# One-off steps of a Sinkhorn chain moved from VectorE to GpSimd, and one load moved from ScalarE's queue to SyncE's

## The edit

The four loads of the second adapters' table go from ScalarE's queue, where they stood behind a wait for slot 1's loads, to SyncE's queue, right behind slot 1's loads and ahead of the store of `tab_av`. Nine one-off steps of each chain go from VectorE to GpSimd, in a new function `k_special` that GpSimd calls at the end of each tick. The product of the two softmaxes moves from tick 105 to tick 10. The step that turns the logits into `zz` stays on VectorE and moves from tick 1 to tick 2.

```diff
--- before.py
+++ after.py
@@ -321,6 +321,9 @@
             sp.dma_start(gate[:, 0:1], bass.AP(io["gate"].tensor, 0, [[0, P], [1, 1]])
                          ).then_inc(in_h, 16)
             load_a(1)
+            for k in range(4):
+                sp.dma_start(a2_tab[:, 2048 * k:2048 * k + 2048],
+                             io["a2c"][:, 2048 * k:2048 * k + 2048]).then_inc(in_a2, 16)
             sp.wait_ge(avt_made, 2)
             sp.dma_start(tab_av, a1t).then_inc(av_out, 16)
             load_a(2)
@@ -685,12 +688,6 @@
             act.dma_start(wct, io["wct"]).then_inc(in_w, 16)
             act.dma_start(wbr.rearrange("p (k c) -> p k c", k=2),
                           io["w_branch"].rearrange("(k p) c -> p k c", p=P)).then_inc(in_w, 16)
-            act.wait_ge(b_in[1], 256)
-            for n in range(2, 4):
-                act.wait_ge(x_in[n], 16)
-            for k in range(4):
-                act.dma_start(a2_tab[:, 2048 * k:2048 * k + 2048],
-                              io["a2c"][:, 2048 * k:2048 * k + 2048]).then_inc(in_a2, 16)
 
             def c_table():
                 tab_ci = tab_c.rearrange("(p i) c -> p (i c)", p=P)
@@ -1098,25 +1095,14 @@
             def tick_first(slot, c, m):
 
                 p0 = c * CP
-                if m == 1:
-                    dve.wait_ge(k_a[c], 2)
-                    dve.tensor_tensor(z24[c], lg_all[:, p0:p0 + CP, :],
-                                      bc(rstd[c], 2, [P, CP, 24]), ALU.mult).then_inc(k_v[c], 1)
-                    dve.wait_ge(in_h, 64)
-                    dve.wait_ge(k_v[c], 1)
-                    dve.tensor_tensor(z24[c], z24[c], bc(base24[:, :], 1, [P, CP, 24]), ALU.add
-                                      ).then_inc(k_v[c], 1)
+                if m == 2:
+
                     dve.wait_ge(k_v[c], 2)
                     dve.tensor_scalar(zz[c].rearrange("p (t i) -> p t i", i=16),
                                       z24[c][:, :, 0:16], 1.0 / TAU, None, ALU.mult
                                       ).then_inc(k_v[c], 1)
-                elif m == 2:
-
                     dve.wait_ge(k_v[c], 3)
                     dve.tensor_reduce(s4(c), z4(c), AX, ALU.max).then_inc(k_v[c], 1)
-                    dve.wait_ge(k_v[c], 4)
-                    dve.tensor_tensor(z4(c), z4(c), bc(s4(c), 3, [P, CP, 4, 4]), ALU.subtract
-                                      ).then_inc(k_v[c], 1)
                 elif m == 3:
 
                     dve.wait_ge(k_v[c], 5)
@@ -1124,9 +1110,6 @@
                                       ALU.max).then_inc(k_v[c], 1)
                     dve.wait_ge(k_a[c], 3)
                     dve.tensor_reduce(s4(c), t4(c), AX, ALU.add).then_inc(k_sum[c], 1)
-                    dve.wait_ge(k_v[c], 6)
-                    dve.tensor_tensor(z4(c), z4(c), bc(d4(c), 2, [P, CP, 4, 4]), ALU.subtract
-                                      ).then_inc(k_v[c], 1)
                 elif 4 <= m < 52:
                     if m == 4:
                         dve.wait_ge(k_a[c], 4)
@@ -1135,12 +1118,6 @@
                 elif m == 52:
                     if not on_pool(slot, c, m):
                         k_weigh(c, HALF - 1, False)
-                elif m == 53:
-                    dve.wait_ge(k_v[c], 13)
-                    dve.wait_ge(k_ln[c], HALF)
-                    dve.tensor_tensor(z4(c), z4(c),
-                                      bc(lcol[c].rearrange("p (t j) -> p t j", j=4), 2,
-                                         [P, CP, 4, 4]), ALU.subtract).then_inc(k_v[c], 1)
                 elif m == 54:
                     dve.wait_ge(k_uv[c], HALF)
                     dve.tensor_reduce(s4(c), kr[c].rearrange("p (t i j) -> p t i j", i=4, j=4),
@@ -1156,39 +1133,22 @@
                 elif m == 104:
                     dve.wait_ge(k_v[c], 16)
                     dve.reciprocal(s4(c), d4(c)).then_inc(k_v[c], 1)
-                elif m == 105:
-                    dd = d_all[:, p0:p0 + CP, :].rearrange("p t (n w j) -> p t n w j", n=4, w=2)
-                    dve.wait_ge(k_v[c], 12)
-                    dve.tensor_tensor(dd[:, :, :, 1, :],
-                                      bc(hp[c][:, :, 4:8], 3, [P, CP, 4, 4]),
-                                      bc(hp[c][:, :, 0:4], 2, [P, CP, 4, 4]), ALU.mult
-                                      ).then_inc(d_ok[c], 1)
 
             def tick_last(c, m):
                 if 4 <= m < 52:
                     k_add(c, m - 3)
                     if m == 4:
 
+                        dve.wait_ge(k_v[c], 7)
                         dve.tensor_reduce(s2(c), zh(c), AX, ALU.max).then_inc(k_v[c], 1)
-                        dve.wait_ge(k_v[c], 8)
-                        dve.tensor_tensor(h4(c), zh(c), bc(s2(c), 3, [P, CP, 2, 4]), ALU.subtract
-                                          ).then_inc(k_v[c], 1)
                     elif m == 6:
                         dve.wait_ge(k_a[c], 5)
                         dve.tensor_reduce(s2(c), h4(c), AX, ALU.add).then_inc(k_v[c], 1)
                     elif m == 7:
                         dve.wait_ge(k_v[c], 10)
                         dve.reciprocal(s2(c), s2(c)).then_inc(k_v[c], 1)
-                    elif m == 8:
-                        dve.wait_ge(k_v[c], 11)
-                        dve.tensor_tensor(h4(c), h4(c), bc(s2(c), 3, [P, CP, 2, 4]), ALU.mult
-                                          ).then_inc(k_v[c], 1)
                 elif m == 52:
                     k_add(c, HALF - 1)
-
-                    dve.tensor_tensor(z4(c), z4(c),
-                                      bc(lrow[c].rearrange("p (t i) -> p t i", i=4), 3,
-                                         [P, CP, 4, 4]), ALU.subtract).then_inc(k_v[c], 1)
                 elif 55 <= m < 103:
                     k_add(c, m - 4)
                 elif m == 103:
@@ -1318,6 +1278,54 @@
                                    bc(uv[c].rearrange("p (t j) -> p t j", j=4), 2,
                                       [P, CP, 4, 4]), ALU.mult).then_inc(k_w[c], 1)
 
+            def k_special(c, m):
+
+                p0 = c * CP
+                z = zz[c].rearrange("p (t i j) -> p t i j", i=4, j=4)
+                h = hp[c].rearrange("p t (w j) -> p t w j", w=2)
+                s = hsum[c].rearrange("p (t w) -> p t w", w=2)
+                if m == 1:
+                    pool.wait_ge(k_a[c], 2)
+                    pool.tensor_tensor(z24[c], lg_all[:, p0:p0 + CP, :],
+                                       bc(rstd[c], 2, [P, CP, 24]), ALU.mult).then_inc(k_v[c], 1)
+                    pool.wait_ge(in_h, 64)
+                    pool.wait_ge(k_v[c], 1)
+                    pool.tensor_tensor(z24[c], z24[c], bc(base24[:, :], 1, [P, CP, 24]), ALU.add
+                                       ).then_inc(k_v[c], 1)
+                elif m == 2:
+                    pool.wait_ge(k_v[c], 4)
+                    pool.tensor_tensor(z, z, bc(small[c].rearrange("p (t i) -> p t i", i=4), 3,
+                                                [P, CP, 4, 4]), ALU.subtract).then_inc(k_v[c], 1)
+                elif m == 3:
+                    pool.wait_ge(k_a[c], 3)
+                    pool.wait_ge(k_v[c], 6)
+                    pool.tensor_tensor(z, z, bc(dif[c].rearrange("p (t j) -> p t j", j=4), 2,
+                                                [P, CP, 4, 4]), ALU.subtract).then_inc(k_v[c], 1)
+                elif m == 4:
+                    pool.wait_ge(k_v[c], 8)
+                    pool.tensor_tensor(h, z24[c][:, :, 16:24].rearrange("p t (w j) -> p t w j", w=2),
+                                       bc(s, 3, [P, CP, 2, 4]), ALU.subtract).then_inc(k_v[c], 1)
+                elif m == 8:
+                    pool.wait_ge(k_v[c], 11)
+                    pool.tensor_tensor(h, h, bc(s, 3, [P, CP, 2, 4]), ALU.mult
+                                       ).then_inc(k_v[c], 1)
+                elif m == 10:
+                    dd = d_all[:, p0:p0 + CP, :].rearrange("p t (n w j) -> p t n w j", n=4, w=2)
+                    pool.wait_ge(k_v[c], 12)
+                    pool.tensor_tensor(dd[:, :, :, 1, :],
+                                       bc(hp[c][:, :, 4:8], 3, [P, CP, 4, 4]),
+                                       bc(hp[c][:, :, 0:4], 2, [P, CP, 4, 4]), ALU.mult
+                                       ).then_inc(d_ok[c], 1)
+                elif m == 52:
+                    pool.wait_ge(k_uv[c], HALF - 1)
+                    pool.tensor_tensor(z, z, bc(lrow[c].rearrange("p (t i) -> p t i", i=4), 3,
+                                                [P, CP, 4, 4]), ALU.subtract).then_inc(k_v[c], 1)
+                elif m == 53:
+                    pool.wait_ge(k_v[c], 13)
+                    pool.wait_ge(k_ln[c], HALF)
+                    pool.tensor_tensor(z, z, bc(lcol[c].rearrange("p (t j) -> p t j", j=4), 2,
+                                                [P, CP, 4, 4]), ALU.subtract).then_inc(k_v[c], 1)
+
             def ticks(slot, k, pts):
```

(1 more changed line is left out.)

## The program it belongs to

```python
x = x + attn(lowrank(x, cond_A, cond_B, ids1), bv_q, bv_k, bv_v)
x = x + ffn(lowrank(x, cond2_A, cond2_B, ids2), W_res, W_pre, W_post, bases, gate, W_branch)

def lowrank(x, A, B, ids):                  # rank 16
    Bx = einsum('bni,bri->bnr', x, B[ids])
    return einsum('bnr,bor->bno', Bx, A[ids])

def attn(x, ...):                           # 4 heads, T = 64, Q = xh*q_bind and so on
    a = where(causal, sigmoid(4 * scale * Q @ K.T), 0);  return a @ V

def ffn(x, ...):                            # 4 streams of 256 channels
    xn = x * rsqrt(mean(x*x) + eps)
    H_res  = sinkhorn((xn @ W_res.T).reshape(4, 4) + H_res_base)
    H_pre  = softmax(xn @ W_pre.T + H_pre_base)
    H_post = softmax(xn @ W_post.T + H_post_base)
    H_res = (1 - g) * I + g * H_res         # g = sigmoid(gate)
    return H_res @ streams(x) + outer(H_post, (H_pre @ streams(x)) @ W_branch)

def sinkhorn(logits):                       # tau = 0.1, 50 rounds
    Z = logits / tau;  u = v = 0
    50 times: u = -logsumexp(Z + v, rows);  v = -logsumexp(Z + u, columns)
    return exp(Z + u + v)
```

## The kernel as it stood

| | before |
|---|---|
| median of 3 runs | 696.51 us (695.23 to 697.4) |
| profiled execution: its time, its span | 695.69 us, 693.9 us |
| busy: PE, VectorE (DVE), ScalarE (ACT), GpSimd (POOL) | 509.7, 460.6, 326.4, 241.2 us |
| moved by DMA | 166.15 MB, mean 239 GB/s |
| chain of waits, share of the span | DVE 40%, PE 20%, ACT 12%, issue 9%, SyncE's queue 8%, POOL 5%, DMA 5% |
| the nine steps of the diff on VectorE, four times each | 4.1 + 2.3 + 3.7 + 1.7 + 2.2 + 1.5 + 1.1 + 1.9 + 1.7 = 20.2 us busy |

### Its profile

The page is one execution under the profiler, slowest core; times in us unless marked ns, Lnnn a source line. Parts: engine busy times, 40 slices in busy tenths (PEclk is TensorE's granted clock), DMA queues, the critical chain, the costliest instruction groups (busy, mean ns, idle before and its releaser), DMA issues.

```text
span 693.9 us, 14501 instructions
## 1 busy us (share of the span) xinstructions
PE 509.7 (73%) x5004; PEld 352.4 (51%) x5004; DVE 460.6 (66%) x1156; ACT 326.4 (47%) x1120; POOL 241.2 (35%) x275
## 2 busy tenths in 40 slices
PE   3648879678897855774651677577768889999996
PEld 3537757566675644554431443344444555556563
DVE  5201124577768878888897288898888898983332
ACT  0014334366655667667767245555554544431110
POOL 0110265622431330233434622444533134434330
PEclk9959868967767778867755597788899799999998
DMA  7999189888766476440290126367678789999997
GB/s 233 353 362 334 21 276 311 253 279 276 244 216 179 136 242 204 124 131 26 58 339 1 62 92 242 113 222 276 241 269 281 269 281 371 353 400 403 399 407 298
DMA packets 91932, 166.15 MB, mean 239 GB/s; under 512 B 12278, under 2 KB 62211, under 8 KB 90771
## 3 DMA queue, kind: packets, MB, share of 16 engines
q1 hardware_dynamic: 86418, 144.57, 60.2%
q0 software_dynamic: 3872, 9.80, 4.4%
q10 hardware_dynamic: 1568, 10.85, 3.9%
HBM read 124.62 MB, written 44.76 MB: 244 GB/s over the span
## 4 chain that ended last, share of the span: by engine, by line
DVE 40%; PE 20%; ACT 12%; issue 9%; SPq 8%; POOL 5%; DMA 5%; ACTq 0%; DVEq 0%; POOLq 0%
DVE zone L1089 14%; DVE zone L1096 11%; DVE xt L1248 7%; ACT zone L790 5%; PE ps L640 4%; ACT ps L794 4%; SPq L310 3%; DMA cbuf<-tab_t 3%; POOL zone L1315 2%; PE ps L648 2%; PE ps L503 2%; PE ps L559 2%; PE ps L442 2%; SPq L366 2%; PE ps L549 2%
## 5 line engine op out<-in xcount | busy, mean ns | idle before, releaser
L790 ACT ACTIVATE zone<-zone 128x64 f32<-128x64 f32 x396 | 99.2, 251 | 171.5 <-DVE zone L1096 170.9
L640 PE MATMUL ps<-cbuf 128*64 128x256 f32 x1024 | 143.1, 424 | 41.6 <-ACT cbuf L904 20.9
L1096 DVE TENSOR_REDUCE zone<-zone 128x64 f32<-128x256 f32 x388 | 151.6, 414 | 24.4 <-POOL zone L1315 18.6
L1089 DVE TENSOR_TENSOR zone<-zone,ps 128x256 f32<-128x256 f32 x314 | 126.2, 416 | 45.9 <-ACT ps L794 45.1
L640 PEld LDWEIGHTS ps<-cbuf 128*64 128x64 f32 x1024 | 75.5, 150 | 95.3 <-issue 54.2
L1248 DVE TENSOR_TENSOR xt<-xt,ps 128x512 f32<-128x512 f32 x128 | 85.2, 679 | 43.6 <-PE ps L648 40.4
L1402 POOL TENSOR_TENSOR ubuf<-d_all,u_all 128x512 f32<-128x512 f32 x64 | 66.6, 1061 | 66.8 <-PE ps L618 57.0
L503 PE MATMUL ps<-xt,bt 128*32 128x128 f32 x2048 | 81.4, 325 | 6.2 <-DMA bt<-in_bx 3.9
L794 ACT ACTIVATE ps<-zone 128x64 f32<-128x64 f32 x318 | 72.4, 228 | 10.0
L503 PEld LDWEIGHTS ps<-xt,bt 128*32 128x32 f32 x2048 | 69.4, 151 | 13.8 <-DMA bt<-in_bx 4.2
L648 PE MATMUL ps<-av,obd 32*128 32x256 f32 x512 | 75.2, 412 | 0.0
(11 more groups left out here) (130 smaller groups left out, 637.5 us busy)
## 6 DMA issues: line engine op xcount, KB each, us to landing
xt<-in_x SPq DMA_DIRECT2D x32, 1024.0 KB, 7.0
xt<-in_xrow SPq DMA_DIRECT2D x32, 1024.0 KB, 7.3
out<-xt SPq DMA_DIRECT2D x32, 1024.0 KB, 6.1
bt<-in_bx SPq DMA_DIRECT2D x256, 64.0 KB
cbuf<-tab_t SPq DMA_DIRECT2D x128, 128.0 KB, 4.0
zone<-in_b2g ACTq DMA_DIRECT2D x2, 2048.0 KB, 12.0
cbuf<-in_a2c ACTq DMA_DIRECT2D x4, 1024.0 KB, 13.4
tab_t<-av SPq DMA_DIRECT2D x8, 512.0 KB
```

The lines of the kernel that those rows point to most:

```text
L640: pe.matmul(ps[64 * q:64 * q + 64, 4 + j, h * HD:(h + 1) * HD], ut[:, u, j, n * P + 64 * q:n * P + 64 * q + 64], t2[:, u, 2 * j + q, :], s ...
L790: act.activation((lrow if row else lcol)[c], small[c], ACT.Ln).then_inc(k_ln[c], 1)
L1089: dve.tensor_tensor(t4(c), (kr if row else kc)[c] .rearrange("p (t i j) -> p t i j", i=4, j=4), bc(uv_at(c, n - 1).rearrange("p (t j) -> p ...
L1096: dve.tensor_reduce(s4(c), t4(c), AX, ALU.add).then_inc(k_sum[c], 1)
```

## Timing with the edit

New time over old: 0.9846, so faster.

The changed kernel takes 684.38 us (median of 4 runs, 683.76 to 690.61) against 696.24 us of the kernel before (4 runs, 695.23 to 697.4). The ratio is 0.9846, with a 95% interval of 0.9802 to 0.9889: 1.5% faster. The profiled execution took 684.4 us, its span is 682.6 us.

What follows compares the result with a forecast made beforehand. The prediction took TensorE's 13.01 us wait at the start and VectorE in the middle (87.28 us busy of 105) as what matters; 696.5 - 10.5 - 4 = 682 us, 8 times in 10 within 673 to 691 us.

Steps and rivals of the forecast that it cites:

- the load's term: Start of the kernel: moving the second adapters' loads off ScalarE starts the second table 11 us earlier, nearly all kept: -10.5 us.
- the steps' term: Middle of the kernel: nine steps costing VectorE 20.2 us in all move to GpSimd: -4 us.
- The steps' weights: Middle: of the nine steps' 20.2 us, two thirds go to hand-overs and a third of what is left is hidden.
- the loads land at about 56.3 us: Start: the second adapters' 4.19 MB, at 301 GB/s after slot 1's landing by 42.4 us, need 13.9 us more.
- The second step: From the second table through its store and gather: nearly all of the 11 us is kept, -10.5 us.
- The forecast's premise: Stretch from the second table through its store and gather: no later load is short there.
- two thirds of the 20.2 us: Middle: share of the nine steps' VectorE cost that goes to hand-overs, as every step now crosses engines.
- The other weight: Middle: a third of what is left of the 20.2 us after hand-overs is hidden in waits that stay.
- The forecast's way to end slower: Chains: GpSimd, behind its gathers, answers late, each of 36 steps holding VectorE 1.1 us: 705 us; chance of slower 0.08.

## Review

### Why the prediction was right, and which terms of it were not

**The main cause.** The change gains 11.9 us (7.7 to 13.8) from two causes of about the same size. Moving the loads alone makes the kernel 0.64% faster (4.5 us of 696.24, interval 2.4 to 6.6): ScalarE no longer holds back the evictions of the first table until slot 1 has landed, TensorE's gap of 13 us is gone, the second table's loads come earlier, and in the changed kernel that table is stored at 73.75 us instead of 79.71 us. Moving the steps alone makes it 0.83% faster (5.8 us, interval 3.3 to 8.4): VectorE, which bounds the middle, has 15.7 us less work (460.6 to 444.9 us busy). Together they give 1.47%, the whole change 1.54%.

**The forecast of 682 us** came within 2.4 us of the measured 684.38 us, with the right sign and both mechanisms. That it came so near is in part luck. Its terms, 10.5 us for the load and 4 us for the steps, make 14.5 us where 11.9 us were measured: the load's term was 6.0 us too large, and the steps' term 1.8 us smaller than the 5.8 us measured. (The steps' weights, worked out, give 4.5 us and not 4.)

**The load term was mis-sized: 10.5 us forecast, 4.5 us measured (2.4 to 6.6).** It had two steps.

The first was that the loads land at about 56.3 us and let the second table start 11 us earlier. The table started 9.7 us earlier with the load moved alone (57.55 us), and 7.7 and 10.6 us earlier in two executions of the changed kernel (59.51 and 56.70 us). The number is near, but its working was wrong: it counted the loads alone, at the 301 GB/s of the first 45 us. The transfer engines gave more (420 GB/s from 48 to 59.5 us, share 1.00), but the first table, finished earlier by this very change, now writes its 2.1 MB in the same stretch. Between the loads' first issue and the second table the engines moved some 7.4 MB in both executions of the changed kernel (19.65 us at 376 GB/s, 18.03 us at 413 GB/s). With these stores put behind the loads on SyncE they moved some 5.1 MB (14.1 us at 364 GB/s), and the time fell from 18.0 to 14.1 us. The Trainium skill's page "DMA: Bandwidth & Descriptors", section "Queues, rings and completion order", says that each transfer engine takes turns between the queues that have work for it; this agrees with those 3.9 us, since the stores slowed the loads down from another queue and did so much less from behind them in the same one.

The second step, and the larger miss, was to keep nearly all of those 11 us to the end. With the load moved alone, 9.7 us at the start of the second table became 7.0 us at its store and 5.8 us when the second and third chains ended; the 4.5 us in time, with their interval, fit a lead of 5.8 us. The loss ahead of the store was not in the sum at all: TensorE, idle ahead of the second table, ran the first 3.5 us of it at a granted clock of 0.50 (1.2 GHz), and the first pass took 6.30 us there and 5.39 us in the changed kernel, where 61 of its 64 matmuls had taken 3.62 us. Not all of that loss comes from the change: with the steps moved alone, where this table has no wait for loads, the clock was 0.62 and the same 61 matmuls took 5.30 us, so the profiled execution of the kernel before was a quick one at this place. How the loss is shared stays open. The forecast's premise that no later load is short didn't hold either, but cost little: the chain of waits now runs through SyncE's issues of later loads, and TensorE waits 0.89 us for one of them (0.48 us with the load alone).

Freeing ScalarE's evictions is not enough by itself. With the loads issued by ScalarE behind its evictions, the first table ran in one piece, the loads landed 19 us later beside slot 2's, the second table started at 67.17 us as before (67.25 us), and the kernel took 0.57% longer than the one before. The other half alone, early loads with the evictions still held back, was not run; the first table's products, which ended at 58.7 us before, would then still have stood ahead of the second table.

**The step term was 4 us, and 5.8 us were measured (3.3 to 8.4)**, so the time doesn't show it to be wrong. The traces show that one of its two weights, two thirds of the 20.2 us (13.5 us) for hand-overs, was too large. VectorE waits 2.2 us and ScalarE 4.4 us for all moved steps together, 6.6 us; with 1.8 us more of waiting for GpSimd's multiplication and 1.6 us by which VectorE's causal mask became slower beside GpSimd, that is 10.0 us. One chain's first four steps took 5.91 us across two engines instead of 7.74 us on VectorE. The other weight, a third of the rest hidden in waits that stay, can't be read apart: with the steps alone the lead was 7.9 us when the third chain ended, and 3.2 us were left of it at the end of that execution; in the whole change 16.1 us shrank to 11.3 us. The last stage sends out a group every 14.5 us with or without the change, with the transfer engines 97 to 98% busy. That the full transfer engines take back a part of an earlier arrival is argued from this and not shown; 1.7 us of it are a quick end of the one profiled execution of the kernel before.

**The forecast's way to end slower, 705 us,** needed GpSimd to answer 1.1 us late in each of 36 steps behind its gathers. It doesn't: 6.6 us of waiting over 36 steps are 0.18 us for each, and 0.28 us with the other 3.4 us that GpSimd's new work costs VectorE.

**What stays open:** which of the nine steps pay (with the two half-way ones back on VectorE the ratio to the kernel before was 0.9808, with an interval that covers most of the whole change's), why the kernel with late loads was slower, not equal, how much of the low clock at the second table is owed to the change, and what the last stage does with an earlier arrival.

### What to carry to other kernels

A wait in an engine's own instruction order, put there only to pace a transfer, also holds back all the work behind it: let a queue issue the transfer whose own order already says what goes first. When such a gap closes, ask what the freed work will send into the same stretch: here its stores held up the loads by some 4 us, and TensorE, idle until the loads were there, came back at half its clock. Short one-off steps of a chain can leave a full engine for a slower one that is mostly idle, if that engine stands ready: the hand-over cost 0.18 us of waiting a step here (0.28 us with what GpSimd's work slowed down elsewhere), against 0.56 us of work taken away.

### What the runs showed of the hardware

GpSimd needs 0.64 us for a step of 128x256 fp32 elements, 0.84 to 1.27 us for 128x384 and 0.42 us for 128x128.

VectorE's operations on two operands in SBUF are slowed beside GpSimd: one of the moved steps took 2.40 us in the kernel before, while GpSimd had three multiplications under way, and in the changed kernel the causal mask on VectorE took 1.49 us beside GpSimd's first steps (in all 16 of them its mean rose from 719 to 816 ns, 1.6 us together). The multiplication that takes one operand from PSUM kept its 416 ns. The Trainium skill's page "SBUF — State Buffer", section "Who interferes with whom", says that VectorE's second SBUF input goes through read ports that it shares with GpSimd, and that an operation with at most one SBUF input, outside the two-port modes, doesn't contend; the traces agree with both. All nine moved steps have two SBUF inputs, so taking them off VectorE also took away their slowing, at a price of 1.6 us for the mask; no run moved other steps for comparison.

TensorE's granted clock was 0.50 (1.2 GHz) in the first 3.5 us of the second table after waits of 1.68, 3.55, 3.56 and 7.92 us for the loads in four profiles, 0.58 and 0.55 after waits of 4.01 and 10.70 us in two others. Where the table had no wait for loads it was 1.00 (2.4 GHz) in the kernel before and 0.62 with the steps moved alone, though TensorE had done much the same ahead of it in both (busy for 2.26 of the last 4.5 us, and for 1.95 of 4.6 us). So the wait just ahead doesn't decide it alone. The kernel before paid at another place: behind its gap of 13.01 us the clock was 0.50 from 45.0 to 48.5 us, and 48 matmuls of the first table took 13.64 us, where 64 in one piece take 14.08 us.
